# Second self-attention stage: denominators by two products with ones, one bank for head products, a third bank for transposes and projections

### What is the reference?

```python
q = jnp.einsum('bsc,hcd->bhsd', xn, wq)
k = jnp.einsum('btc,hcd->bhtd', yn, wk)
v = jnp.einsum('btc,hcd->bhtd', yn, wv)
a = jax.nn.softmax(jnp.einsum('bhsd,bhtd->bhst', q, k) * D ** (-0.5), axis=-1)
if causal:
    s, t = (a.shape[-2], a.shape[-1])
    mask = (jnp.arange(t)[None, :] > jnp.arange(s)[:, None]).astype(a.dtype)
    a = a * mask
o = jnp.einsum('bhst,bhtd->bhsd', a, v)
o = o.transpose(0, 2, 1, 3).reshape(x.shape[0], x.shape[1], H * D)
x_out = x + o @ li1_w + li1_b
```

### What does the change do?

The softmax sums no longer need GpSimd: each denominator is made by two products with ones, one for each half of the keys, added up in the bank. The head products of all slots go to one bank (`O`) instead of two. The freed bank (`FC`) takes the transposes, the values and most query and key projections; the first half of the keys (`ka`) stays in `FB`, the output projection goes to `FA`. The order of the work on TensorE, VectorE and ScalarE changes with it, and three batches instead of one are unrolled ahead of the loop.

```diff
     rounds = [(qt, jp, g0) for qt in range(2) for jp in range(2) for g0 in (0, 2)]
     NR = len(rounds)
-    maxima_in = {slot: [2 * slot, 2 * slot + 1] for slot in range(G)}
     top = [f"max{i}" for i in range(NR)]
-    fa = bank_order([(e, 1) for e in top[0:3]] + [("v", 1), ("max3", 1), ("max4", 1), ("x", 2), ("max5", 1), ("max6", 1),
-                    ("q", 2), ("max7", 1), ("k", 2), ("shift", 1)],
-                    first=[("x", 0), ("q", 0), ("k", 0), ("x", 1), ("q", 1), ("k", 1)] + [(e, 0) for e in top]
-                    + [("shift", 0), ("v", 0)])
-    fb = bank_order([(e, 1) for e in top[0:3]] + [("v", 1)] + [(e, 1) for e in top[3:7]]
-                    + [("q", 2), ("max7", 1), ("k", 2), ("out", -1)],
-                    first=[("q", 0), ("k", 0), ("q", 1), ("k", 1)] + [(e, 0) for e in top] + [("v", 0)])
+    fa = bank_order([(e, 1) for e in top] + [("shift", 1), ("out", -1)],
+                    first=[("qb", 0), ("qb", 1)] + [(e, 0) for e in top] + [("shift", 0)])
+    fb = bank_order([(e, 1) for e in top] + [("ka", 2)], first=[("ka", 0), ("ka", 1)] + [(e, 0) for e in top])
+    fc = bank_order([("va", 1), ("vb", 1), ("x", 2), ("qa", 2), ("qb", 2), ("kb", 2)],
+                    first=[(e, m) for m in range(2) for e in ("x", "qa", "kb")] + [("va", 0), ("vb", 0)])
     with ExitStack() as ctx:
...
-        SC, O, FA, FB = g.bank[0:4], g.bank[4:6], g.bank[6], g.bank[7]
+        SC, O, FA, FB, FC = g.bank[0:4], g.bank[4], g.bank[5], g.bank[6], g.bank[7]
...
+        def home(what, m):
+            if what == "ka":
+                return FB, s.b_full, s.b_free, fb(what, m)
+            if what == "qb" and isinstance(m, int) and m < 2:
+                return FA, s.a_full, s.a_free, fa(what, m)
+            return FC, s.c_full, s.c_free, fc(what, m)
...
                 top(0)
+                if nx:
+                    values(n + 1, 1 - p)
                 ln(0)
                 top(1)
                 ln(1)
                 if has(n, -1):
                     reciprocals(n - 1)
                 ln(2)
-                if nx:
-                    values(n + 1, 1 - p)
                 top(3)
                 ln(3)
                 top(4)
                 ln(4)
                 top(5, 6)
                 if nxx:
-                    project(n + 2, p, "q")
+                    project(n + 2, p, "qa")
                 top(7)
                 if nx:
                     spread(n + 1)
                 if nxx:
-                    project(n + 2, p, "k")
+                    project(n + 2, p, "ka")
                 if has(n, -1):
                     final(n - 1, 1 - p)
...
-            def add_keys(n, h):
-                exps = prob[h % (2 * HG)]
-                pool.wait_ge(s.masked, H * n + h + 1)
-                pool.tensor_tensor(out=exps[:, 0:T], in0=exps[:, 0:T], in1=exps[:, T:2 * T],
-                                   op=ALU.add).then_inc(s.summed, 1)
...
-                    for j in range(HG):
-                        add_keys(n, HG * gr + j)
...
                 for gr in range(G):
                     for j in range(HG):
                         exponent(n, HG * gr + j)
-                    if gr == 1 and has(n, 1):
+                    if gr:
+                        raw_heads(n, gr - 1, p)
+                    elif has(n, -1):
+                        raw_heads(n - 1, G - 1, 1 - p)
+                    if gr == 0 and has(n, 1):
                         values(n + 1, 1 - p)
                     if gr == 2 and has(n, 2):
                         transposed(n + 2, p)
                     if gr == 3 and has(n, 2):
-                        project(n + 2, p, "q")
-                    if gr:
-                        raw_heads(n, gr - 1, p)
-                    elif has(n, -1):
-                        raw_heads(n - 1, G - 1, 1 - p)
-                    if gr == 3 and has(n, 2):
-                        project(n + 2, p, "k")
+                        project(n + 2, p, "qb")
                 if has(n, 1):
                     shift(n + 1, 1 - p)
-
-            per_batch(act, prologue, body, lambda: raw_heads(B - 1, G - 1, 1))
+                if has(n, 2):
+                    project(n + 2, p, "kb")
...
             def numerators(n, gr, p):
                 if gr == 0:
-                    pe.wait_ge(s.b_free, fb("v", n) + 1)
+                    pe.wait_ge(s.c_free, fc("vb", n) + 1)
                 pe.wait_ge(s.masked, H * n + HG * (gr + 1))
-                wait(pe, s.o_free, G * n + gr - 1)
-                bank, first = O[gr % 2], HG * (gr % 2)
+                wait(pe, s.o_free, G * n + gr)
+                bank, first = O, HG * (gr % 2)
                 for j in range(HG):
                     product(bank, j, slice(0, P), V[p][:, 0, HG * gr + j, :], blocks[first + j][:, 4, :], start=True)
                 for j in range(HG):
                     product(bank, j, slice(0, T), V[p][:, 1, HG * gr + j, :], blocks[first + j][:, 2:6:3, :])
 
             def denominators(n, gr):
-                bank, first = O[gr % 2], HG * (gr % 2)
-                pe.wait_ge(s.summed, H * n + HG * (gr + 1))
-                for j in range(HG):
-                    last = product(bank, j, slice(T, 2 * T), g.ones[:, 0:SLOT], prob[first + j][:, 0:T], stop=True)
+                bank, first = O, HG * (gr % 2)
+                pe.wait_ge(s.exp_done, H * n + HG * (gr + 1))
+                for t in range(NT):
+                    for j in range(HG):
+                        last = product(bank, j, slice(T, 2 * T), g.ones[:, 0:SLOT], prob[first + j][:, t * T:(t + 1) * T],
+                                       stop=t == NT - 1)
                 last.then_inc(s.pv_done, 1)
 
...
                     scores(n, slot, p)
                     before = slot > 0 or has(n, -1)
                     at = (n, slot - 1, p) if slot else (n - 1, G - 1, 1 - p)
-                    mine = maxima_in[slot] if nx else []
-                    for i in mine[0:1]:
-                        maxima(n + 1, i, 1 - p)
+                    if nx:
+                        maxima(n + 1, 2 * slot, 1 - p)
                     if before:
                         numerators(*at)
-                    if slot == 1 and nx:
-                        values(n + 1, 1 - p)
+                    if slot == 0 and nx:
+                        values(n + 1, 1 - p, "va")
+                    if slot == 3 and nxx:
+                        project(n + 2, p, "qa")
+                    if before:
+                        denominators(*at[0:2])
+                    if nx:
+                        maxima(n + 1, 2 * slot + 1, 1 - p)
+                    if slot == 0 and nx:
+                        values(n + 1, 1 - p, "vb")
                     if slot == 2 and nxx:
                         transposed(n + 2, p)
                     if slot == 3 and nxx:
-                        project(n + 2, p, "q", "b")
-                        project(n + 2, p, "q", "a")
-                        for i in mine[1:]:
-                            maxima(n + 1, i, 1 - p)
-                    if before:
-                        denominators(*at[0:2])
-                    if slot < 3 or not nxx:
-                        for i in mine[1:]:
-                            maxima(n + 1, i, 1 - p)
-                if nxx:
-                    project(n + 2, p, "k", "a")
-                    project(n + 2, p, "k", "b")
+                        project(n + 2, p, "qb")
+                        project(n + 2, p, "ka")
                 if nx:
                     shift(n + 1)
+                if nxx:
+                    project(n + 2, p, "kb")
                 if has(n, -1):
                     out(n - 1, 1 - p)
...
```

More of the change, by code:

```diff
@@ L925, in wide_self_attention @@
     NR = len(rounds)
-    maxima_in = {slot: [2 * slot, 2 * slot + 1] for slot in range(G)}
     top = [f"max{i}" for i in range(NR)]
-    fa = bank_order([(e, 1) for e in top[0:3]] + [("v", 1), ("max3", 1), ("max4", 1), ("x", 2), ("max5", 1), ("max6", 1),
-                    ("q", 2), ("max7", 1), ("k", 2), ("shift", 1)],
-                    first=[("x", 0), ("q", 0), ("k", 0), ("x", 1), ("q", 1), ("k", 1)] + [(e, 0) for e in top]
-                    + [("shift", 0), ("v", 0)])
-    fb = bank_order([(e, 1) for e in top[0:3]] + [("v", 1)] + [(e, 1) for e in top[3:7]]
-                    + [("q", 2), ("max7", 1), ("k", 2), ("out", -1)],
-                    first=[("q", 0), ("k", 0), ("q", 1), ("k", 1)] + [(e, 0) for e in top] + [("v", 0)])
+    fa = bank_order([(e, 1) for e in top] + [("shift", 1), ("out", -1)],
[3 more added lines that the diff above has]
+                    first=[(e, m) for m in range(2) for e in ("x", "qa", "kb")] + [("va", 0), ("vb", 0)])
     with ExitStack() as ctx:
-        s = sem_space(nc, ctx, name, "a_full a_free b_full b_free negmax_ready scores_ready exp_done "
-                      "masked summed pv_done o_free gathered recip_done shared heads_normed v_ready bias_added")
```

(104 more changed lines are left out.)

### What did one profiled run look like?

The page is one execution under the profiler, slowest core; times in us unless marked ns, Lnnn a source line. Parts: engine busy times, 40 slices in busy tenths (PEclk is TensorE's granted clock), DMA queues, the critical chain, the costliest instruction groups (busy, mean ns, idle before and its releaser), DMA issues. The chain is left out here.

```text
span 2587.9 us, 52645 instructions
## 1 busy us (share of the span) xinstructions
PE 1970.2 (76%) x17188; PEld 1283.6 (50%) x17188; DVE 1707.2 (66%) x4347; ACT 943.4 (36%) x1963; POOL 995.9 (38%) x1735
## 2 busy tenths in 40 slices
PE   2898877759999677777758789887777222599966
PEld 1555544446666344444447566676544111377642
DVE  2666657764445565656623699836677899588779
ACT  0443433332222344444434344441133344355521
POOL 3444331010000477777764344453211355344410
PEclk9999978859999799999989799999888555599969
DMA  4000000000000010000100000000000000000000
GB/s 130 2 0 0 1 2 1 0 1 1 0 0 30 2 28 19 18 18 19 27 19 1 12 1 0 1 0 33 1 1 0 1 0 0 1 1 0 1 5 28
DMA packets 23691, 25.95 MB, mean 10 GB/s; under 512 B 4704, under 2 KB 19488, under 8 KB 23456
## 3 DMA queue, kind: packets, MB, share of 16 engines
q1 hardware_dynamic: 23584, 24.58, 3.8%
HBM read 13.04 MB, written 2.10 MB: 6 GB/s over the span
## 5 line engine op out<-in xcount | busy, mean ns | idle before, releaser
L1002 DVE TENSOR_REDUCE negmax<-bank 128x2 f32<-128x512 f32 x256 | 164.3, 684 | 96.9 <-PE bank L1227 96.8
L1434 POOL TENSOR_TENSOR E<-E,recips 128x512 f32<-128x512 f32 x128 | 133.8, 1045 | 235.4 <-DVE recips L1393 235.2
L1090 POOL TENSOR_TENSOR prob<-prob 128x256 f32<-128x256 f32 x256 | 179.9, 734 | 0.0
L1149 ACT ACTIVATE prob<-bank 128x512 f32<-128x512 f32 x256 | 132.2, 603 | 121.5 <-PE bank L1250 121.4
L401 POOL TENSOR_SCALAR_AFFINE_SELECT prob<-prob 128x256 f32<-128x256 f32 x256 | 99.7, 406 | 194.4 <-ACT prob L441 194.2
L320 DVE TENSOR_REDUCE negmax<-bank 128x2 f32<-128x512 f32 (+1 forms) x192 | 122.9, 683 | 66.4 <-PE bank L502 66.4
L163 POOL TENSOR_SCALAR veps<-mv 128x2 f32<-128x2 f32 x160 | 35.3, 220 | 337.4 <-DVE mv L194 326.3
L1577 PE MATMUL bank<-KX,xT 128*128 128x512 f32 x256 | 144.6, 650 | 23.3 <-ACT KX L1488 17.9
L1084 POOL TENSOR_SCALAR_AFFINE_SELECT prob<-prob 128x256 f32<-128x256 f32 x256 | 98.6, 411 | 155.0 <-ACT prob L1149 150.7
L441 ACT ACTIVATE prob<-bank 128x384 f32<-128x384 f32 x256 | 106.3, 496 | 123.4 <-PE bank L528 123.4
L165 POOL TENSOR_TENSOR rstd<-veps,minus_half 128x2 f32<-128x2 f32 x192 | 136.8, 713 | 16.0
(11 more groups left out here) (346 smaller groups left out, 5232.9 us busy)
## 6 DMA issues: line engine op xcount, KB each, us to landing
shared<-recips SPq DMA_DIRECT2D x64, 128.0 KB, 3.2
out_x<-X SPq DMA_DIRECT2D x16, 128.0 KB, 1.8
row_tile<-in_rows SPq DMA_DIRECT2D x1, 1792.0 KB, 13.9
weights_first<-in_L_w SPq DMA_DIRECT2D x3, 512.0 KB, 5.8
sums<-Oraw SPq DMA_DIRECT2D x64, 16.0 KB, 1.7
ctxT<-in_ctxT SPq DMA_DIRECT2D x2, 256.0 KB, 9.7
weights_first<-in_L_w SPq DMA_DIRECT2D x2, 256.0 KB, 5.0
weights_second<-in_L_w SPq DMA_DIRECT2D x2, 256.0 KB, 3.1
```

The lines of the kernel that those rows point to most:

```text
L1002: dve.tensor_reduce(negmax[:, qt, :].rearrange("p (g j) -> p g j", g=G)[:, g0:g0 + 2, 2 * jp + odd], two_groups(bank), AX_X, ALU.max, nega ...
L1090: pool.tensor_tensor(out=exps[:, 0:T], in0=exps[:, 0:T], in1=exps[:, T:2 * T], op=ALU.add).then_inc(s.summed, 1)
L1149: act.activation(prob[h % (2 * HG)][:, 0:512], SC[h % HG][:, :], ACT.Exp, scale=cfg.scale).then_inc(s.exp_done, 1)
L1434: pool.tensor_tensor(out=by_head(E[u]), in0=by_head(E[u]), in1=recips[u][:, :].unsqueeze(2).to_broadcast([P, HU, TC]), op=ALU.mult).then_i ...
```

### How long did it take before?

| what | before |
|---|---|
| kernel, median of 3 runs | 2592.07 us (2589.72 to 2598.88) |
| profiled execution: its own time / its span | 2589.66 us / 2587.9 us |
| mean granted TensorE clock | 0.882 of full speed |
| busy share of the span: TensorE / VectorE / ScalarE / GpSimd | 76% / 66% / 36% / 38% |
| first score product of this stage (L1250) / last output addition (L1020) starts at | 868.3 us / 1344.0 us |
| key additions on GpSimd (L1090), 256 | 179.9 us busy, 734 ns each |
| masks on GpSimd (L1084), 256 | 98.6 us busy, 411 ns each |
| row maxima on VectorE (L1002), 256 | 164.3 us busy, 684 ns each |
| exponentials on ScalarE (L1149), 256 | 132.2 us busy, 603 ns each |

### What did the forecast say?

The prediction took the order of work on TensorE, with its gaps, to set the stage's end. Closed waits of 55 and 8 us, less 30 for products and 4 for VectorE, gave 29 us less: 2563 us, range 2540 to 2588.

### Faster or slower?

| | before | after |
|---|---|---|
| kernel, median | 2593.03 us (2589.72 to 2598.88, 4 runs) | 2533.07 us (2529.22 to 2537.37, 4 runs) |
| profiled execution: its own time / its span | 2589.66 / 2587.9 us | 2532.63 / 2530.9 us |
| first score product / last output addition of the stage starts at | 868.7 / 1344.0 us | 863.9 / 1282.0 us |
| mean granted TensorE clock | 0.882 | 0.885 |
| key additions on GpSimd | 256, 179.9 us busy | none |

The stage itself, from its first score product to its last output addition, went from 475 to 418 us, so that nearly all of it lies there. (The 868.3 us given above for the first score product is when its weights start to load; the product itself starts at 868.7 us.)

The account below looks back on a forecast made before the run.

Parts of the forecast that it names:

- the five named waits: TensorE's waits for normalised tokens, value, query and key copies, and row maxima before the value projection: 55 of 68 us go.
- smaller ones: TensorE's smaller waits, for the transposed tokens and for GpSimd's key sums: 8 us were expected to go.
- VectorE in the short slots: In the short second and third slots TensorE may wait for VectorE's maxima: 4 us more over the stage.
- The products with ones: 256 added products on TensorE, 0.42 us more in each of 64 slots: 27 us, with 30 us allowed.
- The 256 additions on GpSimd: Taking the key additions off GpSimd was said to save nothing by itself, as GpSimd is not the bound.
- One bank for head products: Should cost nothing: ScalarE empties it right behind the exponentials, while TensorE makes the next scores.

### Why was the prediction right in its direction and wrong in its size?

Forecast were 29 us less, measured are 60 us less (2593.03 to 2533.07 us, ratio 0.9763, 0.9741 to 0.9785), outside the range.

**The main cause.** TensorE's gaps in the stage closed, from 111 to 44 us, while its busy time rose by 8 us only, and this took both halves of the change: with the third bank and the new order alone (additions still on GpSimd) the kernel took 2577.54 us, with the products alone (old banks, old order) 2589.07 us, with both 2533.07 us. Against a kernel before of 2591 to 2593 us that is 13, 2 (within the noise) and 60 us. The new order has so little slack that GpSimd's additions no longer fit beside it: put back in as additions that nobody waits for, they cost 35 us.

**The gaps.** The prediction took 55 of the five named waits, 8 of smaller ones, and gave back 4 for VectorE in the short slots: 59 us less idle time. The stage shows 111 - 44 = 67 us less. The waits for the value, query and key copies are gone, the one for normalised tokens fell from 26.2 to 2.7 us. VectorE's lag was the one new wait, as forecast, but larger than 4 us: the third slot's maxima wait 1.76 us in each batch, 25.6 us over the stage with a few others. The sum of these terms came out 8 us too low, and the waits that were to go went. But the banks and the order do not close the gaps by themselves, as the prediction had it: with the additions still on GpSimd, TensorE's idle time of a batch fell from 6.75 to 5.10 us only, and it waited 32.7 us over the stage for the key sums; in the kernel after it is 2.26 us.

**The products with ones: the step that failed.** The prediction said "I allow 30" for them and took this as TensorE's extra busy time. The products themselves did cost it (that group's busy time rose from 42.7 to 73.0 us), but TensorE's busy time in the stage rose by 8 us only, from 353 to 362. The other groups shrank by 22 us, the scores alone by 15, for the same instructions. So the busy time rose by 22 us less than was forecast and the idle time fell by 8 us more, which together are the 30 us gained beyond the forecast. What was left out is the granted clock: before, the 1.9 us wait ahead of the transposes was in most batches followed by a stretch at half clock (3.5 us in the batch looked at, with scores of 2.22 us instead of 1.16), and over the stage the clock rose from 0.93 to 0.96 once the wait was gone. A gap was priced at its length, where it can cost its length and the slow products behind it. Two runs show this: with the transposes put back ahead of the denominators in the kernel after, the idle time of a batch grew by 1.2 us and the batch by 2.65, at a clock of 0.90, 38 us in all. With that wait filled by unread products the clock was 0.98 and TensorE's own work 2.2 us shorter in each batch; the kernel took 2561.47 instead of 2570.66 us, as the filling itself took 2.2 us of a batch.

The Trainium skill, page "TensorE: Matmul & The Clock Gate", section "HAM oscillation — how this bites in real kernels", describes this pattern: short work between waits, the clock down after each wait, and the next work slow. The trace agrees in kind: 0.51 of full speed behind the wait, 1.00 a few microseconds later. It differs in size: the waits there are of 3 to 5 us, here 1.89 us and a second one of 0.62 us were enough, and in the kernel after a wait of 1.76 us was followed by a slow stretch in seven of twelve batches.

**"The 256 additions on GpSimd save nothing by themselves, since GpSimd is not the bound."** This failed too. In the old order their removal paid for the products, about 28 us (2589.07 us with both, where the products' price alone would have given about 2615, an estimate from 0.44 us in each of 64 slots less 4 us of waits for the sums). In the new order additions that nobody reads cost 35 us. They show in VectorE: in the old order its scaling step took 606 ns beside them and 290 without (its centring went the other way, from 345 to 474), and in the new order its centring took 884 ns instead of 607 and its scaling 408 instead of 292. With the key additions back in the new order a copy of 227 ns took 4.21 us in one batch and ended with GpSimd's last addition. TensorE pays by waiting for VectorE's maxima, 28.0 us in twelve batches beside the unread additions and 21.1 without, and by a clock of 0.92 instead of 0.96. GpSimd's own steps of the layer norm come later as well: VectorE's wait for the reciprocal root rose from 1.0 to 11.7 us in twelve batches.

The Trainium skill, page "SBUF — State Buffer", section "Who interferes with whom", says that a VectorE instruction with two inputs in SBUF contends with a GpSimd instruction that reads SBUF, that one in a two-port mode contends with GpSimd too, and that whichever starts first holds the ports for its whole instruction while the other stands still. The rows agree in direction: the scaling and centring steps read two tensors, and the row maxima, which read one bank of PSUM, stayed at 682 to 686 ns throughout. The copy that took 4.21 us goes further: it outlasted not one GpSimd instruction but eight.

**One bank for head products.** Forecast as free. No wait of TensorE for that bank is in the list of the kernel after; this held.

What stays open: how the 35 us of the unread additions divide between the held-up VectorE instructions and GpSimd's later steps of the layer norm, since no run parted them; and why a wait is followed by a slow stretch in some batches and not in others. The order and the third bank were parted only for the transposes, and the unrolling of three batches ahead of the loop was not tried alone; the batches in the middle of the loop are 3.75 us shorter, and 12 of them make 45 of the 60 us.

### What carries over to other kernels?

Price a wait of TensorE by what follows it too: look in the timeline whether the products behind it are longer than the same ones elsewhere, and in the windows for the clock there; here 1.2 us more idle time in a batch cost 2.65. Before calling an engine that is not the bound free to load, compare the durations of the other engines' instructions with and without it: with GpSimd 76% busy one step of VectorE took twice as long as without its additions, while another was a quarter shorter. And when an order is tightened, test each half of the change alone: two halves that gained 2 and 13 us gained 60 together.

### What did the runs show of the hardware?

A VectorE copy (128 x 128, to bf16) that takes 227 ns in the kernel after took 4.21 us beside a run of eight GpSimd instructions, when the key additions were put back: it started 0.1 us into that run and ended when the run ended. The half-clock stretches looked at came with waits of 1.6 to 2.3 us. One lasted 3.5 us in a batch of the kernel before, where the clock fell 1.1 us after the wait, and another 6.8 us where two such waits lay 1.2 us of products apart and the clock fell within the second. Not every such wait had one: in the kernel after, seven of twelve batches with a wait of 1.76 us did.
